# A recurrent block with a gated feed-forward: the feed-forward one unit earlier, the row factors in two batches

**Profile.** One profiled execution on the slowest core, in us unless ns is written; L12 is line 12 of the kernel. 1 busy time (PEld: TensorE's weight loads), 2 busy tenths in 40 slices (PEclk: granted clock), 3 DMA queues, 4 the chain that ended last, 5 costly groups with the idle time before them and its releaser, 6 DMA issues. The chain is left out here.

```text
span 1889.1 us, 29042 instructions
## 1 busy us (share of the span) xinstructions
PE 1756.0 (93%) x10246; PEld 1332.4 (71%) x10372; DVE 1401.6 (74%) x1590; ACT 1169.9 (62%) x1528; POOL 1249.1 (66%) x1238
## 2 busy tenths in 40 slices
PE   6788999999999999999998999999999999999895
PEld 4566777677776767767776777767777677767674
DVE  7767785977868776777859778687877778687654
ACT  4356665767566666656757666666766666666552
POOL 5327676677657776676767776577766777577563
PEclk9899999999999999999999999999999999999898
DMA  3335444444445444454354444444444543454331
GB/s 114 106 118 171 131 136 143 144 152 142 135 137 164 147 144 145 130 161 142 132 147 149 150 129 143 141 153 147 155 135 130 171 147 125 138 193 155 114 113 67
DMA packets 214867, 264.14 MB, mean 140 GB/s; under 512 B 17377, under 2 KB 153697, under 8 KB 214724
## 3 DMA queue, kind: packets, MB, share of 16 engines
q1 hardware_dynamic: 214724, 262.28, 44.6%
HBM read 190.01 MB, written 72.22 MB: 139 GB/s over the span
## 5 line engine op out<-in xcount | busy, mean ns | idle before, releaser
L1218 PE MATMUL pa<-xn_hi,w_hi 128*128 128x512 f32 x1160 | 499.4, 431 | 12.5 <-ACT sg_out L758 9.6
L1218 PE MATMUL pa<-xn_lo,w_hi 128*128 128x512 f32 x1160 | 466.9, 402 | 0.0
L1218 PE MATMUL pa<-xn_hi,w_lo 128*128 128x512 f32 x1160 | 466.1, 402 | 0.0
L958 DVE SCALAR_TENSOR_TENSOR cv<-raw,w_par,cv 128x1023 f32<-128x1023 f32 (+2 forms) x240 | 364.5, 1519 | 66.7 <-ACT cv L767 58.3
L600 POOL TENSOR_TENSOR w_lo<-w_raw,w_hi 128x512 fp32r<-128x512 f32 x144 | 206.4, 1434 | 232.9 <-issue 126.8
L647 POOL TENSOR_TENSOR yg_lo<-yg,yg_hi 128x512 fp32r<-128x512 f32 x128 | 206.7, 1615 | 185.5 <-ACT yg_hi L798 185.5
L1218 PEld LDWEIGHTS pa<-xn_hi,w_hi 128*128 128x128 f32 x1160 | 225.9, 195 | 63.2 <-issue 15.9
L1218 PEld LDWEIGHTS pa<-xn_hi,w_lo 128*128 128x128 f32 x1160 | 223.2, 192 | 54.6
L1218 PEld LDWEIGHTS pa<-xn_lo,w_hi 128*128 128x128 f32 x1160 | 224.6, 194 | 48.1 <-issue 0.2
L752 ACT ACTIVATE raw<-pa 128x512 f32<-128x512 f32 x160 | 93.1, 593 | 266.1 <-PE pa L1218 265.9
L623 POOL TENSOR_TENSOR xdt<-x_tm,tm 128x512 f32<-128x512 f32 x128 | 134.7, 1053 | 144.4 <-PE p_y L1273 90.2
(11 more groups left out here) (201 smaller groups left out, 3270.0 us busy)
## 6 DMA issues: line engine op xcount, KB each, us to landing
sgx_in<-sgx_d SPq DMA_DIRECT2D x128, 512.0 KB, 3.7
eb<-e_d SPq DMA_DIRECT2D x112, 512.0 KB, 4.2
w_raw<-w_in SPq DMA_DIRECT2D x145, 260.0 KB, 4.0
sgx_d<-sg_out SPq DMA_DIRECT2D x68, 512.0 KB, 5.6
sgx_d<-cv SPq DMA_DIRECT2D x60, 512.0 KB, 3.5
wo_raw<-w_out SPq DMA_DIRECT2D x16, 1032.0 KB, 6.0
acc<-hidden SPq DMA_DIRECT2D x4, 512.0 KB, 5.2
seg_r<-seg_d SPq DMA_DIRECT2D x128, 6.0 KB
```

The source lines that it names most:

```text
L958: dve.scalar_tensor_tensor(out=cv[:, j:L], in0=raw[:, 0:L - j], scalar=w_par[:, t.slot, 3 - j:4 - j], in1=cv[:, j:L], op0=ALU.mult, op1=AL ...
L1218: ins = pe.matmul(out, a, b, start=first and i == 0, stop=last and i == n - 1)
```

**Starting point.**

- median of 3 runs: 1892.52 us (1890.63 to 1893.08)
- profiled execution, own time: 1890.77 us
- its span: 1889.1 us
- mean granted clock of TensorE: 0.97
- busy: TensorE, VectorE, GpSimd, ScalarE: 93%, 74%, 66%, 62%
- 1804 to 1815 us: TensorE busy, granted clock: 10.93 of 11 us, 1.00
- 1778 to 1793 us: TensorE busy, granted clock: 11.51 of 15 us, 0.68
- 1872 us to the end (17.10 us): TensorE, VectorE, GpSimd busy: 0.62, 13.07, 6.17 us

**Reference program.**

```python
x = L0_attn_hidden_states                      # [1, 1024, 512]
xn = _layernorm(x, axis=-1)
s = _L0_attn_ref(xn, ...)                      # [1, 1024, 512]
g = _silu(_L0_ffn_ref(xn, ...))
x = x + s * g
...
# the end of _L0_attn_ref
y = (Y_diag + Y_off).reshape(Bz, L, H, P) + D_residual
y = y.reshape(Bz, L, INTER)
var = jnp.mean(jnp.square(y), axis=-1, keepdims=True)
y = y * jax.lax.rsqrt(var + EPS) * norm_w
y = y * jax.nn.silu(gate)
return y @ out_proj_w.T
...
# _L0_ffn_ref
base_out = jnp.einsum('bsi,oi->bso', x, W) + b
gates = jax.nn.softmax(jnp.einsum('bsi,ei->bse', x, Wr), axis=-1)
proj_r = jnp.einsum('bsi,eri->bser', x, A)
lora_out = jnp.einsum('bser,eor->bseo', proj_r, Bm)
lora_mix = jnp.einsum('bse,bseo->bso', gates * SCALE, lora_out)
return base_out + lora_mix
```

**Patch.** The feed-forward product `ffn(j)` runs in unit 8 + j instead of 9 + j; `ffn(7)` runs at the start of unit 15. For this the load of the last feed-forward input is issued in unit 7, and the weight halves are split at the start of units 8 and 12 on ScalarE, and after the sums of squares on GpSimd. The row factors come in two batches: those of chunks 0 to 5 are reduced and made in unit 14, those of chunks 6 and 7 after the last projection. Chunks 0 and 1 are finished in unit 14, chunks 2 to 5 in unit 15, chunks 6 and 7 at the end. The reduction writes to `pa` instead of `p_seg`.

```diff
+BATCH = (slice(0, 6), slice(6, C))
...
-                    if is_last(g) and u == C:
+                    if is_last(g) and u == C - 1:
                         load_end()
...
+            def split_ffn(h):
+
+                for q in range(2):
+                    n = 2 * h + q
+                    pool.wait_ge(s_fwhi, n + 1)
+                    pool.tensor_tensor(fw_lo[:, 2 * q:2 * q + 2], fw_raw(h, q),
+                                       fw_hi[:, 2 * q:2 * q + 2].bitcast(F32), ALU.subtract).then_inc(s_fwlo, 1)
+
+            def residual(c):
+
+                pool.wait_ge(s_res[0], 16 * (c // 2 + 1))
+                pool.wait_ge(s_fin, c + 1)
+                pool.tensor_tensor(acc[:, c], acc[:, c], x_tm[:, 1, c], ALU.add).then_inc(s_sum[0], 1)
...
                         y_lo(U - 1)
                         sum_squares(U - 1, (u - 1) % C)
+                    if is_last(g) and u in (C, C + 4):
+                        split_ffn(u // (C + 4))
                     if 0 < u % C < C - 1:
                         decay_state(g, u)
...
-                    if is_last(g) and u in (C, C + 4):
-                        for q in range(2):
...
+                    if is_last(g) and u == UNITS - 1:
+                        residual(0)
             groups(pool, body)
             y_lo(At(0, 0, G * UNITS - 1))
             sum_squares(At(0, 0, G * UNITS - 1), C - 1)
-            for c in range(0, C, 2):
...
+            for c in range(2, C, 2):
+                residual(c)
...
+            def root(n, cs):
+
+                act.preload_act_table(ACT.Sqrt)
+                act.wait_ge(s_rms, n + 1)
+                act.activation(rs[:, 1, cs], rs[:, 0, cs], ACT.Sqrt).then_inc(s_rsd, 1)
+
             def body(g):
...
                     for t in early_split(g, u):
                         split_hi(t)
+                    if is_last(g) and u in (C, C + 4):
+                        split_ffn(u // (C + 4))
...
-                    if is_last(g) and u > C:
+                    if is_last(g) and u == UNITS - 2:
+                        root(0, BATCH[0])
+                    if is_last(g) and u >= C:
                         act.preload_act_table(ACT.Silu)
-                        ffn_silu(u - C - 1)
-                    if is_last(g) and u in (C, C + 4):
-                        split_ffn(u // (C + 4))
+                        ffn_silu(u - C)
...
             groups(act, body)
-            ffn_silu(C - 1)
-            act.preload_act_table(ACT.Sqrt)
-            act.wait_ge(s_rms, 1)
-            act.activation(rs[:, 1], rs[:, 0], ACT.Sqrt).then_inc(s_rsd, 1)
+            root(1, BATCH[1])
...
+            def mean_square(n, cs):
+
+                dve.wait_ge(s_sqt, n + 1)
+                dve.tensor_scalar(rs[:, 0, cs], pa[:, 0, cs], 1.0 / (H * HD), EPS, ALU.mult, ALU.add
+                                  ).then_inc(s_rms, 1)
+
+            def scale_rows(n, cs):
+
+                dve.wait_ge(s_rsd, n + 1)
+                rsqrt(cs)
+
+            def finish(c):
+
+                dve.wait_ge(s_acc, (G - 1) * UNITS + C + c + 1)
+                dve.wait_ge(s_ffs, C // 2 + c // 2 + 1)
+                dve.scalar_tensor_tensor(out=acc[:, c], in0=acc[:, c], scalar=rs[:, 5, c:c + 1], in1=x_tm[:, 0, c],
+                                         op0=ALU.mult, op1=ALU.mult).then_inc(s_fin, 1)
+                if c % 2:
+                    dve.wait_ge(s_res[1], 16 * (c // 2 + 1))
+                    dve.wait_ge(s_fin, c + 1)
+                    dve.tensor_tensor(acc[:, c], acc[:, c], x_tm[:, 1, c], ALU.add).then_inc(s_sum[1], 1)
...
+                    if is_last(g) and u == UNITS - 2:
+                        mean_square(0, BATCH[0])
+                        scale_rows(0, BATCH[0])
+                        finish(0)
+                        finish(1)
+                    if is_last(g) and u == UNITS - 1:
+                        for c in range(2, 6):
+                            finish(c)
                     if not (is_first(g) and u == 0):
                         add_out((u - 1) % C, U - 1)
...
-            dve.wait_ge(s_sqt, 1)
...
+            mean_square(1, BATCH[1])
+            scale_rows(1, BATCH[1])
+            finish(6)
+            add_out(C - 1, At(0, 0, G * UNITS - 1))
+            finish(7)
...
+            def square_sums(U, cs):
+
+                ge(pe, s_pa, 2 * TILES)
+                ge(pe, s_ssq, U.times(3) + 3)
+                for c in range(cs.start, cs.stop):
+                    ins = pe.matmul(pa[:, 0, c:c + 1], ssq[:, c], mask[:, P - 1:P], start=True, stop=True)
+                ins.then_inc(s_sqt, 1)
+
             def body(g):
...
+                    if not more:
+                        ffn(C - 1)
                     chunk(g, u)
                     own_state(g, u)
+                    if is_last(g) and u == UNITS - 2:
+                        square_sums(U - 1, BATCH[0])
                     before = conv_before(g, u)
                     for t in before:
                         transpose_out(t, 0)
-                    if is_last(g) and u > C:
-                        ffn(u - C - 1)
+                    if is_last(g) and u >= C and more:
+                        ffn(u - C)
...
             groups(pe, body)
-            ffn(C - 1)
             project_out(At(0, 0, G * UNITS - 1), NHG * TH)
-            pe.wait_ge(s_m, 2 * G * UNITS)
-            pe.wait_ge(s_ssq, 3 * G * UNITS)
-            for c in range(C):
-                ins = pe.matmul(p_seg[:, 0, c:c + 1], ssq[:, c], mask[:, P - 1:P], start=True, stop=True)
-            ins.then_inc(s_sqt, 1)
+            square_sums(At(0, 0, G * UNITS - 1), BATCH[1])
```

More of the change, by code:

```diff
@@ L729, in _ @@
             sum_squares(At(0, 0, G * UNITS - 1), C - 1)
-            for c in range(0, C, 2):
-                pool.wait_ge(s_res[0], 16 * (c // 2 + 1))
-                pool.wait_ge(s_fin, c + 1)
-                pool.tensor_tensor(acc[:, c], acc[:, c], x_tm[:, 1, c], ALU.add).then_inc(s_sum[0], 1)
+            for c in range(2, C, 2):
+                residual(c)
         @block.scalar
@@ L942, in link, with rsqrt @@
                 dve.wait_ge(s_dve, steps[0])
[L944 to L950, removed]
+            def rsqrt(cs):
+                link(dve.reciprocal(rs[:, 2, cs], rs[:, 1, cs]))
+                link(dve.tensor_tensor(rs[:, 3, cs], rs[:, 2, cs], rs[:, 2, cs], ALU.mult))
+                link(dve.tensor_tensor(rs[:, 4, cs], rs[:, 3, cs], rs[:, 0, cs], ALU.mult))
+                link(dve.tensor_scalar(rs[:, 3, cs], rs[:, 4, cs], -0.5, 1.5, ALU.mult, ALU.add))
+                link(dve.tensor_tensor(rs[:, 5, cs], rs[:, 2, cs], rs[:, 3, cs], ALU.mult))
+            def mean_square(n, cs):
[14 more added lines that the diff above has]
+                    dve.tensor_tensor(acc[:, c], acc[:, c], x_tm[:, 1, c], ALU.add).then_inc(s_sum[1], 1)
             def taps(t):
@@ L1072, in _ @@
             dve.wait_ge(s_std, 1)
-            rsqrt(0)
+            rsqrt(slice(0, C))
             for c in range(C):
```

**Estimate beforehand.** TensorE was taken to set the pace until the last projection, VectorE and GpSimd the end from 1872.66 us. The sum was 1892.5 - 10.9 + 1.7 + 2.8 = 1886.1 us, range 1881 to 1890.5 us.

**After the run.** Run time went up by 1.4%.

The changed kernel took 1915.87 us (median of 4 runs, 1912.94 to 1920.73) against 1891.58 us before: a ratio of 1.014, with a 95% interval of 1.012 to 1.016. The medians lie 24.3 us apart, where about 6 us less was predicted. The profiled execution took 1914.96 us, with a span of 1913.2 us against 1889.1 us.

A forecast was written before the change was run, and what follows sets the result against it.

The forecast's parts named there:

- the price of the new waits: Units 8, 9 and 12: new waits for low weights add 2.8 us and 1.7 us to the forecast sum.
- the slowed first part of one product: Unit 9 of the kernel before: first part took 2.18 us against 1.41, used for the wait moved to unit 8.
- Units 8 and 9 are 2.8 us longer: Units 8 and 9: the low weights' wait moves to unit 8, with the output weights' split behind it; 2.8 us together.
- a loss of 1.7 us: Unit 12: low weights queue behind the sums of squares; TensorE waits 4.4 us in place of 2.7.
- Product 7 waits for the roots and the SiLU: Late units: yg_hi, square-root and SiLU tables and the bank's emptying hold ffn(7) until about 17.8 us.
- a wait of 1.7 and a reduction of 1.3: Unit 14: the reduction waits 1.7 us for the sums of squares and takes 1.3 us.
- From that `yg_hi` to the end 10.9 us less: From yg_hi of unit 14 to the end of the span: about 38.4 us in place of 49.25.
- The strongest way to the other side: New waits each lower TensorE's clock, about 4.9 us more three times, giving about 1901 us; slower kernel: chance 0.06.
- the three that were counted: Units 9, 12 and 15, before whose work new waits might lower TensorE's clock, about 4.9 us each.

The follow-up runs named there:

- the row factors' part alone: Against the kernel before, only row factors in two batches and earlier finishing of chunks; feed-forward products stay at their old places: 1886.28 us, ratio 0.9981.
- the feed-forward part alone: Against the kernel before, only feed-forward products one unit earlier with weights split early; all eight chunks finished after the last projection: 1906.39 us, ratio 1.0082.

**Why the prediction was wrong.**

The main cause of the outcome is TensorE's clock, and it is shown: with products of no use put into the waits, and nothing else changed, the changed kernel took 1887.5 us in place of 1915.9, level with or a little under the kernel before (ratio 0.9985, 0.997 to 1.0). The step of the prediction that failed is the price of the new waits: each was counted at its own length, and of the slower clock behind it the sum held no more than the slowed first part of one product; with the waits filled, that clock gave back about 28 us. In the changed kernel the granted clock fell to half behind the new waits (0.50 in unit 12 from 1840 to 1844 us), that is, to the lower of its two levels, 1.2 and 2.4 GHz. Over the units concerned it was 0.64 to 0.78, and 1.00 in the two units without a long wait. A feed-forward product took 8.1 us at the lower level against 4.2, a projection 4.6 to 4.9 against 3.0. TensorE was busy 21.0 us longer with the same products.

The Trainium skill, "TensorE: Matmul & The Clock Gate", section "What's actually happening", says that the throttled clock is the default and activity releases it. The traces here agree: unit 14 ran at 0.66 with its waits empty and at 1.00 with them filled.

Step by step ("filled" is the changed kernel with the products of no use in its waits; `yg_hi` is ScalarE's copy that follows each output projection and so marks the end of a unit on TensorE):

- *Units 8 and 9 are 2.8 us longer, since the first product still waits for its low weights, only a unit earlier.* They were 9.1 us longer: TensorE was idle 2.1 us more and busy 7.0 us more, of which one more product, moved here from the end, is 4.2 at full clock. The order of the waits was read rightly; the price of the clock was taken from the first part of one product (2.18 us against 1.41), while in the changed kernel the whole product and the projection behind it ran at half, and most of the next product again (0.55 over its 7.5 us). Filled, the two units are only 0.8 us longer, but against 29.13 us that were slowed themselves (0.77); where the old order kept 1.00 there, with only the row factors changed, they took 22.6 us.
- *In unit 12 the low weights come at 7.7 us after `yg_hi`, a loss of 1.7 us.* They came at 7.4 us and the wait was 4.2 us where it had been 2.4 in unit 13. Units 12 and 13 lost 7.3 us, and 1.8 us filled. The wait and its size were right, and what failed was to price it at its own length: behind the 2.4 us of the kernel before the clock had stayed at 1.00, behind the 4.2 us it fell to half.
- *Product 7 waits for the roots and the SiLU, to about 17.8 us after the `yg_hi` with which unit 14 begins.* It started at 24.4 us, after a wait of 4.3 us. By the forecast's own figures unit 14 has about 13.6 us (10.6, a wait of 1.7 and a reduction of 1.3), which leaves 4.2 from the next `yg_hi` to the product. The 4.2 us are what was measured (1876.09 to 1880.29); unit 14 took 20.2 us at a mean clock of 0.66, against 14.6 filled and 14.0 with the row factors' part alone, both at 1.00.
- *From that `yg_hi` to the end 10.9 us less.* It was 8.1 us more. Filled it is 43.75 us against 49.25, so 5.5 us less. Two errors lie here. The larger, 13.6 us, is the clock of units 14 and 15 and of the last projection. The other is that about half of the forecast gain is not there at full clock either: the last projection needs the sum that empties its bank, and VectorE makes that sum only after finishing four chunks. TensorE stood idle 4.7 us for it; filled, the projection was held back by 5.0 us, and with the feed-forward part alone, where VectorE finishes no chunk before that sum, the wait was 0.9 us. The forecast names no such wait. That it makes up the whole missing half is an inference from these sizes; no run moved the sum ahead.
- *The strongest way to the other side: new waits lower the clock, some 1901 us.* That is what happened, in more places than the three that were counted, so the mechanism was known and was left out of the sum with a chance of 0.06 for a slower kernel. The profile before already showed one such wait and a clock of 0.68 behind it.

Filled, the changed kernel took 1887.5 us, near the forecast of 1886, but the terms under it are others than those of the forecast (0.8 for 2.8, 5.5 for 10.9), so this nearness is in part luck.

Of the two parts of the change, the feed-forward part alone cost 0.82% (0.54 to 1.1): 15.7 us in the units with the weights' splits, less 4.2 us at the end. The row factors' part alone made no difference that the runs can tell (ratio 0.9981, 0.9957 to 1.0005). Together they cost more than the sum of both: units 14, 15 and the end took 57.3 us together, and 45.1 us with either part alone. Why the clock fell in unit 14 with both parts and not in the profiled execution of the row factors' part, behind the same wait of 1.81 us, stays open.

**What to carry to other kernels.**

Where one engine sets the pace and its clock depends on its being busy, a wait costs its own length and, if the clock falls, the same again or more in the work behind it; here 1.8 us more of a wait cost 7.3 us. Price both, by rows of a stretch that already ran at half clock. Work that is moved ahead on the engine that sets the pace has to have its inputs ready there; here the weights' split came 4 us too late, and the gain of 5.5 us at the end was lost several times over. A busy share of 93% in both kernels hides it; compare busy time for the same count of instructions, and read the granted clock by stage.

**What the runs showed of the hardware that was not expected.**

The clock does not follow the length of one wait alone. In the changed kernel the clock fell during the one-column products behind a wait of 1.81 us (0.74 in their first us, 0.50 after it, 2.27 us for them); the same wait, with 1.47 us for the same products, left it at 1.00 in the execution with the row factors' part alone. In that same execution a wait of 2.36 us in unit 13 left the clock at 1.00, while behind one of 2.40 us in unit 15 the next 5.5 us ran at a mean of 0.69.

Units 8 and 9 with unchanged code took 29.1 us at a mean clock of 0.77 in one execution and 22.6 us at 1.00 in another, with nearly the same idle time of TensorE (6.4 and 6.3 us). So two executions of the same code differed by some 6 us for this reason alone.
